# The order of every engine's steps, written out as one list per engine, in a two-layer vision network

### What does this kernel compute?

```python
# layer 0, x: 8 images, 256 channels, 16 x 16
x_freq, x_spac = ln_c(dct_8x8(x)), ln_c(x)                # windows of 64 tokens
stf = idct_8x8(win_attn(q=x_spac, k=x_freq, v=x_freq))    # 8 heads of 32, relative bias
fts = win_attn(q=x_freq, k=x_spac, v=x_spac)
y = conv3x3(conv1x1(concat(stf, fts)))
y = relu(batch_norm(y))                                   # mean and variance over all 8 images
t = tokens(x + y)
t = t + fc2(gelu(fc1(layer_norm(t))))                     # 256 -> 512 -> 256
# layer 1
t = t + causal_attention(layer_norm(t))                   # 256 tokens an image, 16 heads of 16, rotary
xn = layer_norm(t)
gate = softmax(top_2(xn @ gate_w.T))
t = t + sum(gate[:, e] * (xn @ expert_w[e].T) for e in range(8))
```

### What was edited?

The slots and the functions that sort them are gone. In their place stands one string for each engine and block, a letter a step; a letter's n-th use is the step's n-th turn, over the images and, inside an image, over its parts. No step is added, removed or altered in what it computes, and within one engine each step still takes the images in turn. Three waits are added and one semaphore is split, so that the steps stay ordered in the new lists: the matmuls of `weigh` wait for the low part of the values, the first expert for the low part of its input, the statistics for the step's last image, and the second group of weight chunks counts on a semaphore of its own. The lists of SyncE, ScalarE, GpSimd and of VectorE in the first block are left out below.

```diff
-WINDOW_SLOT = [
-    ("act_values", 0, 0), ("dve_statistics", -1), ("pe_values", 0, 0), ("sp_load", 1), ("dve_first", -1),
-    ("pool_deviation", 0), ("sp_first", 1), ("dve_shift", 0, 0), ("dve_bias", 0, 1), ("pe_queries", 0, 1),
-    ("act_values", 0, 1), ("dve_max", 0, 1), ("dve_shift", 0, 1), ("dve_sums", 0), ("act_out", 1), ("pe_values",
...
-def window_order():
-
-    timed = []
-    for k in range(-1, B + 1):
-        for n, (name, lag, *which) in enumerate(WINDOW_SLOT):
-            if 0 <= k - lag < B:
-                timed.append((k + n / len(WINDOW_SLOT), (name, k - lag, *which)))
-    return [item for _, item in sorted(timed, key=lambda x: x[0])]
+WINDOW_ORDER = {
...
+    "pe": (
+        "dfcoqvvqsdsttcwwqvvuqpsdsnnntcntnnwwvvuqqpsdsnnnntctnnwwvvuqqpsdsnnnntctnnwwqvvuqpsdsnnntcntnnwwvvuq"
+        "qpsdsnnnntctnnwwvvuqqpsdsnnnnttcnnwwvvuqqpssnnnnttnwnwupnnnnnn"),
+    "act": (
...
+def turns(step, parts):
+
+    for c in range(B):
+        for part in parts or ((),):
+            yield step, c, part
+
+
+def in_order(order, steps):
+
+    left = {letter: turns(step, parts) for letter, (step, *parts) in steps.items()}
+    for letter in order:
+        step, c, part = next(left[letter])
+        step(c, *part)
 
 
-MLP_SLOT = [
-    ("load", 0), ("widen", 4), ("mlp_normalise", 2), ("mlp_base", 2), ("mlp_low", 3), ("narrow", 5),
-    ("statistics", 5), ("tokens", 1), ("mlp_channels", 2)]
-FILL_FROM, FILL_SLOT, FILL_END = 4.25, 3.0, 31.0
-IMAGE_SLOT = [
-    ("out_project", 1), ("store", 2), ("moe_statistics", 1), ("split", 0, 0), ("maxima", -1, 0), ("attend", 0,
-    1), ("maxima", -1, 1), ("maxima", -1, 2), ("rotate", -2, 0), ("moe_normalise", 1), ("split", 0, 1),
-    ("maxima", -1, 3), ("norm_channels", 1), ("attend", 0, 2), ("logits", 1), ("rotate", -2, 1), ("expert", 1,
-    0), ("attend", 0, 3), ("stack", -2), ("maxima", -1, 4), ("weigh", 0, 0), ("expert", 1, 1), ("rotated_low",
-    -2), ("maxima", -1, 5), ("split", 0, 2), ("expert", 1, 2), ("weigh", 0, 1), ("maxima", -1, 6), ("expert", 1,
-    3), ("maxima", -1, 7), ("split", 0, 3), ("expert", 1, 4), ("maxima", -1, 8), ("values", -2), ("maxima", -1,
-    9), ("weigh", 0, 2), ("expert", 1, 5), ("maxima", -1, 10), ("expert", 1, 6), ("maxima", -1, 11),
-    ("qkv_normalise", -3), ("weigh", 0, 3), ("out_channels", 0), ("shifts", -1), ("shift_rows", -1), ("expert",
-    1, 7), ("out_split", 0), ("qkv_channels", -3), ("attend", -1, 0), ("qkv_low", -3)]
-
-
-def image_order():
-
-    timed = []
-    for c in range(B + max(lag for _, lag in MLP_SLOT)):
-        for n, (name, lag) in enumerate(MLP_SLOT):
-            if 0 <= c - lag < B:
-                timed.append((c + n / len(MLP_SLOT), (name, c - lag)))
-    behind = [item[1] for item in IMAGE_SLOT]
-    for c in range(min(behind), B + max(behind)):
-        start, length = (FILL_FROM + (c - min(behind)) * FILL_SLOT, FILL_SLOT) if c < 0 else (FILL_END + c, 1)
-        for n, (name, lag, *which) in enumerate(IMAGE_SLOT):
-            if 0 <= c - lag < B:
-                timed.append((start + length * n / len(IMAGE_SLOT), (name, c - lag, *which)))
-    return [item for _, item in sorted(timed, key=lambda x: x[0])]
+IMAGE_ORDER = {
+    "pe": (
+        "ttttmmwtwmnwmntqmwnrtwrmnmtvwnwqnmaaraawaraaanavaaansqeaearaaerieaiaavaaqaiaaisoeuaearaacelxrixeaaxi"
+        "aavaxaxaiaxxsixoqeaueaaracelixxreaxavaiaxaxaaiaxxisqxoeuaearacaelxixreaxaiaxxiavaxaaxaqixsoeauearaac"
+        "elixxreavaiaxaxiaqaaxxiaxxsoeuaeaarcaelixreaxxaixaiaxaaxavaxisxoeuaeaacaelxieaaxiaxaxaxaixaiaxxsoeue"
+        "celixexxixxixxixouclxxxxxxxx"),
+    "act": (
...
+    "dve": (
+        "lltltllmttlmmnstnsmmqllnttrrsnmmsnsvtqnaaamraaaraasnaaavahsinqaaasrrwaaaaavwaaawahwioqueaaaragxwraaw"
+        "axaxaxaaxawhxxwvioxaqueaaargxxwraxaaavxaxwaaahwxwxiqxoueaaargxwxaraawxxaaawvaxxaahwxixoqaueaargwaraa"
+        "xxawvaxxaaaqwxxahwxixoueaaargxaawrxxawaxaaxaawxahxiwxoueaaaagwavaxxaaxawxawxaxahxwixouegxwxxwxxwxxwx"
+        "ouegxxxxxxxx"),}
 
...
 
-        def run(steps):
-            for name, c, *which in window_order():
-                if name in steps:
-                    steps[name](c, *which)
+        def run(engine, steps):
...
                 for n, slot, _, width, src, _, _ in weight_chunks(*step_of(c)):
-                    freed(sp, weights_split, n - 1)
+                    if n <= CONV_CHUNKS + 1:
+                        freed(sp, weights_split, n - 1)
+                    else:
+                        sp.wait_ge(second_split, n - 1 - CONV_CHUNKS)
                     sp.dma_start(stage[slot][:, 0:width], src).then_inc(weights_loaded[slot], 16)
...
-                    last.then_inc(weights_split, 1)
+                    last.then_inc(second_split, 1)
...
             def weigh(c, gr):
 
                 n = c * GROUPS + gr
+                if gr == 0:
+                    pe.wait_ge(v2_lo, c + 1)
...
             def expert(c, e):
-                if e == 1:
+                if e == 0:
+                    pe.wait_ge(n3_lo, c + 1)
+                elif e == 1:
                     pe.wait_ge(gate_step, c * 9 + 1)
...
-            run({"tokens": tokens, "mlp_channels": mlp_channels, "widen": widen, "narrow": narrow,
-                 "qkv_channels": qkv_channels, "rotate": rotate, "values": values, "maxima": maxima, "shifts": shifts,
-                 "attend": attend, "weigh": weigh, "out_channels": out_channels, "out_project": out_project,
-                 "norm_channels": norm_channels, "logits": gate_logits, "expert": expert})
+            run("pe", {
+                "t": (tokens,), "m": (mlp_channels,), "w": (widen,), "n": (narrow,), "q":
+                (qkv_channels,), "r": (rotate, (0,), (1,),), "v": (values,), "a": (maxima, (0,),
+                (1,), (2,), (3,), (4,), (5,), (6,), (7,), (8,), (9,), (10,), (11,),), "s":
+                (shifts,), "e": (attend, (0,), (1,), (2,), (3,),), "i": (weigh, (0,), (1,), (2,),
+                (3,),), "o": (out_channels,), "u": (out_project,), "c": (norm_channels,), "l":
+                (gate_logits,), "x": (expert, (0,), (1,), (2,), (3,), (4,), (5,), (6,), (7,),)})
...
                 def step(c):
+                    freed(dve, ln["mv"][m], c)
                     dve.wait_ge(ready, c + 1)
```

More of the change, by code:

```diff
@@ L148, in window_order @@
-def window_order():
-    timed = []
-    for k in range(-1, B + 1):
-        for n, (name, lag, *which) in enumerate(WINDOW_SLOT):
-            if 0 <= k - lag < B:
-                timed.append((k + n / len(WINDOW_SLOT), (name, k - lag, *which)))
-    return [item for _, item in sorted(timed, key=lambda x: x[0])]
+WINDOW_ORDER = {
+    "sp": (
+        "lfllwlwwwwwlwlllw"),
+    "pe": (
+        "dfcoqvvqsdsttcwwqvvuqpsdsnnntcntnnwwvvuqqpsdsnnnntctnnwwvvuqqpsdsnnnntctnnwwqvvuqpsdsnnntcntnnwwvvuq"
+        "qpsdsnnnntctnnwwvvuqqpsdsnnnnttcnnwwvvuqqpssnnnnttnwnwupnnnnnn"),
+    "act": (
+        "nfocwvvqqneettttcwvvuqqwpnettettcvvCCuqqpneettttcCCwwvvuqqpneettttcCCvvuqqpneettttcCCvuvqqpwneCetttt"
+        "cCuvvqqpnCeettttcvvCuqqpeettttwuwpCCCC"),
+    "pool": (
+        "ddpdpwwwdwwpdpdpdpdpwwpw"),
+    "dve": (
+        "sfcevvqqosbmhbmhttttuwcwevvOqqysbmhbmhuttttcwwvOvqqysbbmhmhuttttcwwvvOqqysbbmhmhuttttcwwvvOqqysbmhbm"
+        "huttttcwwvvOqqysbmhbmhuttttcwwvvOqqysbbmhmhuttttcwwvvOqqybbmmhhuttttwwOynnnnnnnnnnnnnnnn"),}
@@ L176, in image_order @@
-def image_order():
-    timed = []
-    for c in range(B + max(lag for _, lag in MLP_SLOT)):
-        for n, (name, lag) in enumerate(MLP_SLOT):
-            if 0 <= c - lag < B:
-                timed.append((c + n / len(MLP_SLOT), (name, c - lag)))
-    behind = [item[1] for item in IMAGE_SLOT]
-    for c in range(min(behind), B + max(behind)):
-        start, length = (FILL_FROM + (c - min(behind)) * FILL_SLOT, FILL_SLOT) if c < 0 else (FILL_END + c, 1)
-        for n, (name, lag, *which) in enumerate(IMAGE_SLOT):
-            if 0 <= c - lag < B:
-                timed.append((start + length * n / len(IMAGE_SLOT), (name, c - lag, *which)))
-    return [item for _, item in sorted(timed, key=lambda x: x[0])]
+IMAGE_ORDER = {
+    "sp": (
+        "llllllllsssssttsststtttt"),
+    "pe": (
[4 more added lines that the diff above has]
+    "act": (
+        "llttllltppmmltwppmlwltwqmpmtkwtpwmpsmwtvqkpmwwsvqqkaiaiaiasviukaiaoinagiqsaivukaiaoingasivqaikuaqioa"
+        "ngiaisavikuaiaonagqiiaviskuaioangaiiaisuaioanagviiaiuaiaonagiiaiuong"),
+    "pool": (
+        "tttmtwmmwstwmmttwwarssswtmmmwwarpparppssospparppoppasrppoppparpoppparpoppparpoppppoppppo"),
+    "dve": (
+        "lltltllmttlmmnstnsmmqllnttrrsnmmsnsvtqnaaamraaaraasnaaavahsinqaaasrrwaaaaavwaaawahwioqueaaaragxwraaw"
+        "axaxaxaaxawhxxwvioxaqueaaargxxwraxaaavxaxwaaahwxwxiqxoueaaargxwxaraawxxaaawvaxxaahwxixoqaueaargwaraa"
+        "xxawvaxxaaaqwxxahwxixoueaaargxaawrxxawaxaaxaawxahxiwxoueaaaagwavaxxaaxawxawxaxahxwixouegxwxxwxxwxxwx"
+        "ouegxxxxxxxx"),}
@@ L270, in windows @@
         weights_loaded = sems("weights_loaded")
```

(80 more changed lines are left out.)

### Where does the old version spend its time?

One profiled execution on the slowest core, in us unless ns is written; L12 is line 12 of the kernel. 1 busy time (PEld: TensorE's weight loads), 2 busy tenths in 40 slices (PEclk: granted clock), 3 DMA queues, 4 the chain that ended last, 5 costly groups with the idle time before them and its releaser, 6 DMA issues.

```text
span 735.5 us, 20279 instructions
## 1 busy us (share of the span) xinstructions
PE 622.5 (85%) x8800; PEld 530.3 (72%) x8800; DVE 468.2 (64%) x1032; ACT 345.9 (47%) x549; POOL 247.5 (34%) x258
## 2 busy tenths in 40 slices
PE   6748899999989899564897788898989898988867
PEld 5636878888878788353785656687878787877755
DVE  2577769686777787213664525586868686867445
ACT  5454546363637463127875225444454535361610
POOL 1010111213030303004985417373645454543430
PEclk9869999999999999686998868799999999999997
DMA  7203001011010000002213031121304040300000
GB/s 280 80 3 128 16 3 55 4 54 41 16 69 3 2 3 3 1 0 57 64 32 66 29 43 44 31 60 29 70 20 73 16 74 16 74 16 1 16 15 16
DMA packets 16889, 29.78 MB, mean 40 GB/s; under 512 B 1952, under 2 KB 10400, under 8 KB 15904
## 3 DMA queue, kind: packets, MB, share of 16 engines
q1 hardware_dynamic: 16800, 28.49, 15.3%
HBM read 22.19 MB, written 6.29 MB: 39 GB/s over the span
## 4 chain that ended last, share of the span: by engine, by line
PE 36%; DVE 9%; ACT 5%; POOL 3%; issue 2%; DVEq 0%; POOLq 0%; ACTq 0%
PE ps L203 20%; DVE mx L1419 3%; PE ps L1150 3%; PE ps L1102 3%; PE ps L1128 2%; PE ps L1131 2%; PE ps L1013 2%; PE ps L1134 1%; PE ps L1105 1%; POOL hl L1328 1%; DVE acc L1509 1%; DVE st L1358 1%; ACT prob L1267 1%; ACT wide L1238 1%; DVE t L1464 1%
## 5 line engine op out<-in xcount | busy, mean ns | idle before, releaser
L1342 POOL TENSOR_TENSOR e2l<-prob,e2h 128x1536 f16<-128x1536 f32 x32 | 98.7, 3103 | 20.2 <-ACT e2h L1273 20.2
L203 PE MATMUL ps<-secondh,ch_moe 128*128 128x256 f16 (+1 forms) x320 | 82.5, 265 | 3.4 <-DVE cl_moe L1369 3.1
L203 PE MATMUL ps<-secondl,ch_moe 128*128 128x256 f16 (+1 forms) x320 | 82.8, 265 | 0.0
L203 PE MATMUL ps<-secondh,cl_moe 128*128 128x256 f16 (+1 forms) x320 | 82.7, 265 | 0.0
L1419 DVE TENSOR_REDUCE mx<-ps 128x2 f32<-128x512 f32 (+1 forms) x96 | 65.5, 682 | 26.1 <-PE ps L1105 26.0
L520 PE MATMUL ps<-yh,wconvh 128*128 128x240 f16 (+2 forms) x288 | 78.3, 272 | 4.0 <-POOL yl L676 4.0
L676 POOL TENSOR_TENSOR yl<-y,yh 128x128 f16<-128x128 f32 x32 | 12.6, 427 | 198.6 <-ACT yh L626 198.6
L520 PE MATMUL ps<-yh,wconvl 128*128 128x240 f16 (+2 forms) x288 | 78.2, 271 | 0.0
L520 PE MATMUL ps<-yl,wconvh 128*128 128x240 f16 (+2 forms) x288 | 78.1, 271 | 0.0
L1267 ACT ACTIVATE prob<-ps 128x1536 f32<-128x1536 f32 x32 | 46.5, 1452 | 47.9 <-PE ps L1134 47.9
L1509 DVE SCALAR_TENSOR_TENSOR acc<-ps,gate,acc 128x256 f32<-128x256 f32 x112 | 49.0, 479 | 27.3 <-PE ps L203 27.3
(11 more groups left out here) (220 smaller groups left out, 2082.8 us busy)
## 6 DMA issues: line engine op xcount, KB each, us to landing
weights_stage<-in_second SPq DMA_DIRECT2D x6, 684.0 KB, 4.1
qs<-rope_scratch SPq DMA_DIRECT2D x24, 128.0 KB, 3.7
ks<-rope_scratch SPq DMA_DIRECT2D x24, 128.0 KB, 5.5
weights_stage<-in_wconv SPq DMA_DIRECT2D x6, 384.0 KB, 4.4
xw<-in_xw SPq DMA_DIRECT2D x8, 256.0 KB, 2.7
xc<-in_xc SPq DMA_DIRECT2D x8, 256.0 KB, 2.7
rope_scratch<-rh SPq DMA_DIRECT2D x8, 256.0 KB, 2.3
rope_scratch<-rl SPq DMA_DIRECT2D x8, 256.0 KB, 2.3
```

The source lines that it names most:

```text
L203: last = nc.tensor.matmul(out_ap, lhs[x], rhs[w], start=done == 0, stop=done == n - 1)
L1342: nc.gpsimd.tensor_tensor(el[n % 2][:], prob[n % 2][:], eh[n % 2][:], ALU.subtract).then_inc(e2_lo, 1)
```

### What were the times without the change?

| | before |
|---|---|
| median of 3 runs | 736.01 us (731.77 to 737.94) |
| the profiled execution's own time | 737.27 us |
| its span | 735.5 us |
| TensorE matmuls busy | 622.5 us (85%) |
| TensorE weight loads busy | 530.3 us (72%) |
| VectorE busy | 468.2 us (64%) |
| ScalarE busy | 345.9 us (47%) |
| GpSimd busy | 247.5 us (34%) |
| mean granted TensorE clock | 0.93 |

### What happened to the run time?

Faster: a run takes 3.9% less time than it did.

The changed kernel takes 706.89 us (median of 4 runs, 705.27 to 707.61) against 735.89 us before: a ratio of 0.961, 95% interval 0.9564 to 0.9655. That is 29 us less, where 18 us had been forecast. The profiled execution took 707.53 us with a span of 705.7 us.

The account below looks back on a forecast made before the run. TensorE was taken to bound the kernel wherever images overlap fully, so nothing was booked there. Waits 12 us, clock 4 us and tail 2 us made 18 us: 736 - 18 = 718 us, 8 in 10 between 702 and 732.

Parts of the forecast that it names:

- The work is the same and TensorE bounds the overlapped stretches, so nothing is booked there: Where images overlap fully: TensorE's matmuls fill 37.75 of 40 us (520 to 560 us), so 0 us gained.
- Half of 14.1 + 9.7 us of waits in the MLP and attention start, 12 us: 280 to 480 us: half of TensorE's waits for normalised MLP tokens (14.1 us) and VectorE's maxima (9.7 us) goes, 12 us.
- 4 us of clock: 410 to 440 us: the low clock (0.67) costs 7.4 us; denser matmuls bring half back, 4 us.
- Tail, 2 us: From 700 us on: 12.4 us idle, mostly the last image's single chain; 2 us gained.
- start, 0: First 40 us: 12.2 us idle behind loads the first image needs in any order; 0 gained.
- The other side, rigid lists that stall all engines: Steps longer than planned stall other engines; the 23.8 us of waits grow by half, 748 us; slower by over 1%: 0.07.

### Why the prediction's direction was right and its size was not

The gain of 29 us is the sum of two: some 17 us in the window block, where nothing was booked, and some 12 us in the image block, where the forecast had nearly all of its 18 us.

**The work is the same and TensorE bounds the overlapped stretches, so nothing is booked there.** This step failed, and it is the missing half of the gain. It read TensorE's 37.75 us busy of 40 us in one stretch of the attention part and let it stand for the window block too. There TensorE was busy for 159.1 of 170.7 us over five images before, and for 155.5 of 160.5 us after, so an image went from 34.1 to 32.1 us. With the new window lists alone the kernel took 718.79 us instead of 735.73 us, 16.9 us less. One step carries most of it: VectorE's statistics of the next image, moved ahead of the score bias, gave 722.06 us with everything else old, and five images took 161.9 us instead of 170.7 us. VectorE stood idle for 2.5 us an image waiting for the scores, and then did those 2 us of statistics behind the scores. Two chains hung on them: the normalisation of the next image, for which TensorE waited 4.3 us in five images, and the last subtraction before the exponentials, whose low part it waited 1.4 us for. Both waits were gone with the statistics early. No kernel moved one chain without the other; by these waits the first is the larger.

**A GpSimd hold-up behind VectorE as the reason.** The prediction did not name it; the expectation for the moved statistics did, and it fell. A small GpSimd add lasted 0.92 us next to VectorE's long subtraction and 0.20 us otherwise, but in the faster kernel later GpSimd operations were held up instead: 4.1 us in all, against 5.8 us. With the statistics placed behind the subtraction the hold-up was gone, and the time was 734.75 us against 731.62 us: no gain. There the statistics came later as well, and TensorE's wait for the normalised image grew from 4.3 to 6.2 us.

**Half of 14.1 + 9.7 us of waits in the MLP and attention start, 12 us, plus 4 us of clock.** The sum of 16 us is near what was measured there: 17.3 us in the two traces up to the first attention output, of which 4 us are scatter (138.4 to 139.5 us in four other traces of the old image lists, against 142.6 us in that of the kernel before), and 12.2 us in the time of the kernel with only the image lists new (723.5 us against 735.73 us). That the number fits is partly luck, for its reasons do not hold. The 14.1 us wait for normalised tokens did fall to 1.7 us, but a kernel in which it is 1.7 us as well and the attention steps keep their old order took 717.53 us, the time of the new windows alone (718.79 us): the MLP part was as long as before, the time had gone elsewhere. The 9.7 us wait for the maxima stayed at 9.7 us. Beside the new MLP order the gain needs the attention steps in their new places: with them GpSimd's rotary sum for the second image began 78.7 us into the block instead of 85.2 us, its first attention split 97.8 us instead of 111.0 us. GpSimd's list, on the engine with the least work, has to fit the others: with its old list alone put back the kernel took 757.36 us, 50 us more. That is the price of a mixture, not a share of the gain. Which single step of the attention carries the gain, and whether the new MLP order is needed for it, stays open; no kernel tried either.

**Clock.** Up to the first attention output the time at the lower level fell from 57 to 25 us and TensorE's busy time for the same work by 9.1 us (109.9 to 100.9). Part of that is the same scatter: another trace of the old image lists had 47 us at the lower level and 105.6 us busy, so 4.7 us of busy time belong to the lists, beside the 4 us booked; the other 8.4 us are idle time of TensorE (32.8 to 24.4 us), where 12 us were booked. As a lever of its own the clock did not pay here: extra matmuls in the waits of the old image lists raised it from 0.83 to 0.86, and the kernel took 720.63 us, beside 718.79 us without them. Those matmuls take time themselves, so this does not price the clock alone.

**Tail, 2 us, and start, 0.** From the last projection to the end 24.0 us became 23.3 us: 0.8 us for the 2 us booked. (The 12.4 us of idle time that it started from counted 736 us as the end; the span ends at 735.5 us, so it was 11.9 us.) The first image's output in the window block came at 64.5 us instead of 65.4 us: 1 us where 0 was booked.

**The 2.4 us lost in the full attention part** were booked as 0, and their cause stays open. With the attention steps in their old order seven traces took 240.7 or 240.8 us there and one 243.2 us; with the new ones five traces took 240.2, 241.5, 242.4, 243.1 and 244.9 us. The three longest (243.1, 243.2 and 244.9 us) go with a lower mean clock (0.97 to 0.98 in place of 0.99). So some of it is scatter, and the new lists may cost a microsecond or two.

**The other side, rigid lists that stall all engines,** did not happen in the lists as given, but the danger was real and underpriced: one VectorE step put back cost 43 us, since ScalarE's new list has the normalisation ahead of the exponentials and so hangs on that step, and TensorE waited 26.1 us for exponentials in the window block.

Left open: whether and by which steps the rest of the window lists adds the remaining 16.9 - 13.7 = 3.2 us; the intervals of the two kernels overlap.

### What carries over to other kernels?

Judge an overlapped stretch per block and by the time of one round, not by one busy share: 93% busy TensorE hid 2 us of 34 in each image. Look for a filler step that stands on the chain directly behind an idle wait of the same engine, and move it into the wait before rearranging anything else. Treat the lists of all engines as one object: here a step order that was good with one engine's list cost 40 to 50 us with another's, and a wait that vanishes from the busiest engine proves nothing until the stretch is shorter.

### What did the runs show of the hardware?

- A tiny GpSimd operation that met VectorE's float32 subtraction of 128x1024, both inputs in SBUF, took about the rest of that subtraction longer: 0.92 us on average instead of 0.20 us for an add, 1.91 instead of 1.01 us for a power, which ended 0.87 us behind the subtraction. Beside VectorE's bias step, which reads its scores from PSUM and one input from SBUF, the same two took 0.20 and 1.01 us. The Trainium skill ("GPSIMD Engine Reference", section "Specifications") says that GpSimd shares its SBUF interfaces with VectorE and contends with VectorE instructions that have two SBUF inputs; this case's traces agree. With the hold-up gone, and the statistics one step later, the kernel took 734.75 us beside 731.62 us.
- Executions of the same lists differ by the granted clock. From the start of the image block to the first attention output the old lists took 142.6 us at a mean clock of 0.80 and 138.4 us at 0.83, with TensorE's matmuls busy for 109.9 and 105.6 us.
- The granted clock fell for 17 us at the start of the image block, behind TensorE's 6.5 us wait for the batch norm. Filling that wait with matmuls cut the time at the lower level up to the first attention output from 25 to 17 us, and the way to that point took 124.3 us against 125.3 us.
